# Two C products moved to later steps, the image's identity product issued before the last sums, and eight keep-busy products behind the last output products

**Profile.** The page is one execution under the profiler, slowest core; times in us unless marked ns, Lnnn a source line. Parts: engine busy times, 40 slices in busy tenths (PEclk is TensorE's granted clock), DMA queues, the critical chain, the costliest instruction groups (busy, mean ns, idle before and its releaser), DMA issues. The chain is left out here.

```text
span 544.7 us, 8781 instructions; the slowest of 8 cores (539.2 to 544.7 us)
## 1 busy us (share of the span) xinstructions
PE 480.5 (88%) x3322; PEld 220.4 (40%) x3322; DVE 424.5 (78%) x424; ACT 296.2 (54%) x561; POOL 339.0 (62%) x223
## 2 busy tenths in 40 slices
PE   5988898989988887999879886997699899998996
PEld 4342222222222222353112221342367777886883
DVE  2576999999999999999999999899444355544641
ACT  1588776684465563845765443344254338652463
POOL 5451999769958999999959999997100060000400
PEclk9999899999999999999969999999899999999898
DMA  6605974845696795899658588891060000000000
GB/s 155 167 1 120 233 167 119 210 106 144 155 197 174 177 216 149 182 196 229 157 126 181 139 169 195 207 232 39 15 229 1 1 2 2 2 1 0 3 2 14
DMA packets 22186, 65.59 MB, mean 120 GB/s; under 512 B 5072, under 2 KB 7184, under 8 KB 21888
## 3 DMA queue, kind: packets, MB, share of 16 engines
q1 hardware_dynamic: 21120, 63.38, 49.0%
q0 software_dynamic: 768, 1.57, 1.3%
q10 hardware_dynamic: 256, 0.08, 0.1%
HBM read 63.51 MB, written 1.51 MB: 119 GB/s over the span
## 5 line engine op out<-in xcount | busy, mean ns | idle before, releaser
L1059 POOL TENSOR_TENSOR m_dBx<-m_dtx,m_brep 128x1024 f32<-128x1024 f32 x95 | 222.3, 2367 | 36.5 <-DVE m_hst L1198 21.9
L823 ACT ACTIVATE m_dA<-m_dt,m_aneg 128x512 f32<-128x512 f32 x180 | 119.0, 684 | 119.3 <-DVE m_hst L1202 91.4
L1202 DVE TENSOR_TENSOR_SCAN m_hst<-m_dA,m_dBx 128x1024 f32<-128x1024 f32 x60 | 136.8, 2281 | 2.3 <-ACT m_dA L823 1.9
L506 PE MATMUL m_crep<-m_bcs,m_pickf 64*64 64x512 f32 x712 | 99.6, 633 | 33.8 <-DVE m_hst L1178 33.7
L564 PE MATMUL m_acc<-m_hst,ident 64*64 64x512 f32 (+1 forms) x768 | 124.0, 615 | 3.7 <-DVE m_hst L1178 2.5
L1178 DVE TENSOR_TENSOR m_hst<-m_hst,m_crep 128x1024 f32<-128x1024 f32 x86 | 103.0, 1197 | 4.0 <-PE m_crep L506 3.8
L1744 POOL COPY t_xw<-t_xnp 97x100 f32<-97x100 f32 (+2 forms) x66 | 15.9, 302 | 100.0 <-DVE t_xnp L1870 100.0
L564 PEld LDWEIGHTS m_acc<-m_hst,ident 64*64 64x64 f32 (+1 forms) x768 | 33.5, 138 | 82.4 <-issue 69.7
L506 PEld LDWEIGHTS m_crep<-m_bcs,m_pickf 64*64 64x64 f32 x712 | 19.3, 133 | 100.1 <-DVE m_hst L1178 80.4
L1209 DVE TENSOR_TENSOR_SCAN m_hst<-m_dA,m_hst,m_dBx 128x512 f32<-128x512 f32 x30 | 38.5, 1283 | 1.1
L1205 DVE TENSOR_TENSOR_SCAN m_hst<-m_dA,m_dBx 128x512 f32<-128x512 f32 x30 | 36.4, 1212 | 0.0
(11 more groups left out here) (266 smaller groups left out, 707.0 us busy)
## 6 DMA issues: line engine op xcount, KB each, us to landing
m_brep<-bc SPq DMA_DIRECT2D x190, 256.0 KB, 5.1
m_crow<-bc SPq DMA_DIRECT2D x20, 256.0 KB, 5.8
t_table<-in_table SPq DMA_DIRECT2D x1, 1526.0 KB, 9.4
t_table<-in_table SPq DMA_DIRECT2D x1, 1045.5 KB, 11.6
feat<-m_fe SPq DMA_DIRECT2D x4, 192.0 KB, 5.3
m_hst<-in_w_in SPq DMA_DIRECT2D x1, 672.0 KB, 5.6
m_cw<-in_convw SPq DMA_DIRECT2D x1, 672.0 KB, 6.9
m_wout<-in_wout SPq DMA_DIRECT2D x1, 576.0 KB, 7.8
```

The costliest lines, as they stand in the source:

```text
L506: return pe.matmul(dst[LO * i:LO * i + LO], pickf[rows, at, i:i + 1].broadcast_to([LO, LO]), half(bcs[rows, t, :], h), start=True, stop=True)
L823: nc.scalar.activation(dA_half(q), half(dt[:, i % DT_RING, :], h), ACT.Exp, scale=aneg[:, t, j, s:s + 1]).then_inc(dA_done, 1)
L1059: pool.tensor_tensor(dBx[:, g % B_RING, :], dtx[:, i % DTX_RING, :], brep[:, g % R_RING, :], ALU.mult).then_inc(dBx_done, 1)
L1202: dve.tensor_tensor_scan(out, dA[:, a:a + L], inp, 0.0, ALU.mult, ALU.add).then_inc(scan_done, 1)
```

**Starting point.**

- median of 3 runs: 548.46 us (548.43 to 549.62)
- profiled execution, its own time: 546.51 us
- span of its slowest core (core 2): 544.7 us
- spans of the eight cores: 539.2 to 544.7 us
- mean granted clock of the cores: 0.967 to 0.983
- busy: PE / DVE / ACT / POOL: 88% / 78% / 54% / 62%
- DVE busy from 250 to 260 us: 9.96 of 10 us
- DVE busy from 340 to 350 us: 8.11 of 10 us

**Reference program.**

```python
def step(s, inp):
    xt, dtt, bt, ct = inp
    dA = jnp.exp(dtt[:, :, None] * A)
    s = s * dA + (dtt * xt)[:, :, None] * bt[:, None, :]
    return (s, jnp.einsum('bds,bs->bd', s, ct))
...
y = ys.transpose(1, 0, 2) + xh * dsk
y = y * jax.nn.silu(z)
return jnp.einsum('bld,cd->blc', y, opw)
...
gate = jax.nn.sigmoid((row_feat + col_feat + diag_feat + anti_feat) / 4.0)
return x * gate
...
x = x + _L0_conv_ref(_gn(x), ...)   # the scans
x = x + _L1_conv_ref(_gn(x), ...)   # softmax(q k) v over 1024 pixels
x = x + _L2_conv_ref(_gn(x), ...)
x = x + _L3_conv_ref(_gn(x), ...)
```

**Change tried.** C products of steps 45 and 80 go back to VectorE, and those of steps 49 and 83 go to GpSimd. Four of the eight indirect gathers that GpSimd issues (`BACK_AT`) move from steps 80, 82, 84 and 85 to 79 to 82. The product that puts the image into PSUM through an identity is issued in step 95 between the broadcast and the sum of step 93, where it stood before the sum of step 95. Behind the last output products TensorE is given eight fp32 products of 128x256 whose results nobody reads.

```diff
-FEAT_AT, BACK_AT = {58 + 2 * n: n for n in range(KT // 2)}, {g: kt for kt, g in enumerate([69, 70, 71, 72, 80, 82, 84, 85])}
+FEAT_AT, BACK_AT = {58 + 2 * n: n for n in range(KT // 2)}, {g: kt for kt, g in enumerate([69, 70, 71, 72, 79, 80, 81, 82])}
...
-POOL_C = [34, 37, 45, 58, 61, 80, 87, 90, 93, 94]
+POOL_C = [34, 37, 49, 58, 61, 83, 87, 90, 93, 94]
...
                 replicate(g)
                 if g == 0:
                     project_z(2)
+                if g == STEPS - 1:
+                    pe.wait_ge(scan_done, STEPS - 1)
+                    pe.wait_ge(pre_done, 1)
+                    pe.matmul(img_ps[0][0:C], ident[0:C, 0:C], img, start=True, stop=False)
                 if g - 2 in DEFER:
                     total(g - 2)
...
-            pe.wait_ge(scan_done, STEPS - 1)
-            pe.wait_ge(pre_done, 1)
-            pe.matmul(img_ps[0][0:C], ident[0:C, 0:C], img, start=True, stop=False)
             total(STEPS - 1)
...
             last_tile(1, 0)
             last_tile(1, 1)
+            keep_warm(8, half(crep, 0))
```

**Effect.** New time over old: 0.9929, so faster.

| | before | after |
|---|---|---|
| median of 18 runs | 547.52 us | 543.66 us |
| ratio, 95% interval | | 0.9929, 0.9908 to 0.9949 |
| profiled execution, its own time | 546.51 us | 541.97 us |
| span of its slowest core | 544.7 us (core 2) | 540.2 us (core 2) |
| fastest core | 539.2 us | 534.3 us |

The change made the kernel 3.9 us faster (the interval allows 2.8 to 5.0 us), against a forecast of 3.9 us. The forecast started from the 548.46 us of the first three runs of the kernel before. On each side one of the 18 runs (571.65 and 570.02 us) was in a slower state of the chip; it counts in the median and not in the ratio.

What follows compares the result with a forecast made beforehand. VectorE was taken to set the pace through the scans, stopping only where TensorE is late. The terms 1.5 + 1.0 + 1.4 = 3.9 us took 548.46 to 544.6 us, range 542.6 to 547.0 us.

Steps and rivals of the forecast that it cites:

- Step 80: Scans: with its C product off GpSimd, TensorE's 3.98 us idle time goes and step 83 needs no broadcast; 1.5 us gained.
- the backlog that was to stay: Step 85: the image's products, the skip product and two totals meet there, so part of TensorE's backlog stays; 1.5 us counted.
- The last sum: Step 95: its sum waits for the 1.10 us identity product; placed before sum 93 it fits TensorE's waiting time; 1.0 us gained.
- The clock at the attention's start: Attention's start: eight keep-busy products of about 3.4 us avoid half clock, shrinking small products and 2.05 us warm-up; 1.4 us gained.
- Step 45 to 49: Scans: moving this C product changes nothing where VectorE is already full; no gain counted.
- The way of the forecast to a slower kernel: Keep-busy products at half clock hold back attention, step 85's totals open 2 us waits; about 552.9 us; slower by over 0.3%: 0.04.

**Why the prediction was right, and where a step of it missed.**

The main cause of the gain is TensorE's clock at two places where TensorE had run out of work: on a core that nothing else disturbed, about 1.7 us at step 80 and about 1.35 us at the attention's start, of 4.4 us in all. Another 1.1 us come from the order of TensorE's products at the last sum. The prediction put 3.9 us down to three terms and 3.9 us were measured (547.52 to 543.66 us; ratio 0.9929, 0.9908 to 0.9949). The terms on undisturbed cores come to 1.94 + 1.10 + 1.35 = 4.4 us, with the first counted 0.4 us too low. That the total still came out to the tenth is luck: the interval alone is 2.2 us wide, and the slowest of eight cores gained less than the terms.

**Step 80, counted at 1.5 us, measured 1.94 us.** The prediction said that the idle 3.98 us of TensorE at step 80, with the clock's fall behind them, make VectorE wait while the image's products follow, and that part of the backlog would stay. With only this product moved to step 83, and four gathers with it, the time from the scan of step 79 to the gating fell from 60.22 to 58.28 us; VectorE's waits for broadcasts there fell from 2.7 to 0.8 us. Of the backlog that was to stay, a wait of 0.41 us at step 86 is left (and one of 0.43 us at step 91, where it had been 0.10), so what would stay was counted too high. The clock is most of it: with the product left at step 80 and the idle time cut to 2.26 us by repeated broadcasts, the clock held on four cores and fell on four; the former took 58.5 us and the latter 60.2 us. That step 83 needs no broadcast, which the prediction named beside it, is worth 0.24 us, or about 0.4 us if the gathers' new places, which cost 0.2 us, are taken out (57.0 us with the old ones, 57.2 with the new).

**The last sum, counted at 1.0 us, measured 1.1 us.** With the identity product put back ahead of the sum of step 95, the same stretch was 58.27 instead of 57.18 us on the typical core and the wait before the gating 2.31 instead of 1.21 us. TensorE had a product of 1.10 us between the last data and the last sum, and an idle time of 1.12 us a moment earlier.

**The clock at the attention's start, counted at 1.4 us, measured about 1.35 us.** Without the eight keep-busy products the way from the gating to the attention's first row maximum took 16.1 to 16.6 us on seven of eight cores, with them 15.16 us on all. They were forecast to last 3.4 us and to end together with VectorE's last statistics; they lasted 3.72 us and ended 0.15 us behind them. The attention's first statistics instruction starts 0.45 us after the last one of the scans' part, where it started 0.32 us after it before the change: the products' overhang costs about 0.13 us.

**Step 45 to 49: the outcome was right, the reason was not.** The prediction said that VectorE "stops only where TensorE is late", so that this move changes nothing where VectorE is already full. In truth VectorE falls 0.7 us behind between steps 45 and 64 (65.65 us become 66.35 us up to step 65), with two new waits of 0.3 us each, one for GpSimd's product and one for a broadcast. It makes this good at the scan of step 65, which had been standing still for 2.2 us in the middle of what the profile calls busy: on core 1 of the kernel before, VectorE counts as busy for 10.00 of the 10 us from 270 to 280. That is the step that missed: a wait for GpSimd was hidden in a scan's record, and a full busy count was not all work. With the C product left at 45 the two fastest cores took the same 294.7 us from step 10 to the gating (294.6 with it at 49).

**What kept 4.4 us from showing in full.** Each core's clock also falls at places of its own. In the profiled execution after the change it fell on cores 2 and 5 at about 229 us and cost them 2.6 us by step 79; they were the slowest two (540.2 and 540.1 us, the others 534.3 to 536.4). They had been 2.2 to 3.7 us behind the other six by the scan of step 10 already, with a granted clock on core 2 of 0.76 from 60 to 70 us where core 3 had 1.00. The fall at 229 us could not be tied to the change: a fall between 215 and 235 us came on 10 of 32 cores in the four profiles with the C product of step 45 on GpSimd (none of them in the kernel before, five in the changed kernel with only this move undone) and on 2 of 32 in the four with that of step 49 there. The mean span of all eight cores depends less on such falls; over the 4 to 19 executions of each kernel it is known to 0.2 or 0.3 us. It went from 542.5 to 537.2 us, so the average core gained 5.3 us; with only the C product of step 80 and the gathers moved it was 539.9 us, with the idle time at step 80 cut instead 541.4, and the changed kernel without the keep-busy products had 539.1, with the identity product late 538.5. Where the 0.9 us beyond the three terms come from stays open. The way of the forecast to a slower kernel did not come about: TensorE stayed busy, and the clock at 1.00, through the keep-busy products.

**What to carry to other kernels.**

- Look for idle time of TensorE just ahead of dense work, not for idle time as such. The clock cost more than the missing work: behind 3.98 us of idle time a broadcast and two sums took 1.99 + 2.69 us instead of 1.09 + 1.90, which is 1.7 us more, and the engine that waits for them paid it.
- Where an in-order engine's last result waits, see whether a product with earlier inputs stands between the last data and that result, and whether there is a gap of its length ahead of it.
- Measure a change of 1 us in a kernel whose slowest core varies by several by the distance between two fixed instructions on every core; here those distances agreed within 0.1 us on most cores where the intervals of the whole time could not tell variants apart. Then see whether the mean span of all cores moves by as much.
- Compare the longest record of a group of equal instructions with its median. An engine that is busy without a gap can still be standing still inside a record.

**What the runs showed of the hardware.**

The scan of step 65 is one of six that read both inputs from SBUF (`dAx`, `dBx`), where ordinary scans read the decay from PSUM. Beside a GpSimd product that was already running, it stood still until GpSimd's run of products ended. Core 1 of the kernel before: GpSimd's three products end at 272.70; the scan starts at 270.33, and 4.52 less its usual 2.28 us is 2.24 us of standing still.

```profile
265.69 7.01 POOL L1059 TENSOR_TENSOR m_dBx<-m_dtx,m_brep 128x1024 f32<-128x1024 f32 x3
270.33 4.52 DVE L1198 TENSOR_TENSOR_SCAN m_hst<-m_dAx,m_dBx 128x1024 f32<-128x1024 f32 x1
```

Of the six scans of this kind on the same core (shortest, median and longest in ns) only this one stands out. In the other five (steps 16, 17, 31, 32 and 66) GpSimd has no product running:

```profile
L1198 DVE TENSOR_TENSOR_SCAN m_hst<-m_dAx,m_dBx x6: 2273/2282/4521, 105.6 to 277.0; 128x1024 f32<-128x1024 f32 x6
```

An ordinary scan, with its decay in PSUM, is not held up by a running product (core 2 of the kernel before):

```profile
337.26 2.34 POOL L1059 TENSOR_TENSOR m_dBx<-m_dtx,m_brep 128x1024 f32<-128x1024 f32 x1
338.23 2.28 DVE L1202 TENSOR_TENSOR_SCAN m_hst<-m_dA,m_dBx 128x1024 f32<-128x1024 f32 x1
```

Core 0 of the kernel after, where VectorE comes 0.7 us later and GpSimd ends at the same place:

```profile
265.75 6.99 POOL L1061 TENSOR_TENSOR m_dBx<-m_dtx,m_brep 128x1024 f32<-128x1024 f32 x3
271.04 3.85 DVE L1200 TENSOR_TENSOR_SCAN m_hst<-m_dAx,m_dBx 128x1024 f32<-128x1024 f32 x1
```

Core 5 of the kernel after, where VectorE was late by more and met only the end of GpSimd's work:

```profile
271.82 7.03 POOL L1061 TENSOR_TENSOR m_dBx<-m_dtx,m_brep 128x1024 f32<-128x1024 f32 x3
278.71 2.29 DVE L1200 TENSOR_TENSOR_SCAN m_hst<-m_dAx,m_dBx 128x1024 f32<-128x1024 f32 x1
```

The longest such wait came on core 0 of the changed kernel with the gathers in their old places:

```profile
270.00 6.98 POOL L1061 TENSOR_TENSOR m_dBx<-m_dtx,m_brep 128x1024 f32<-128x1024 f32 x3
272.93 6.20 DVE L1200 TENSOR_TENSOR_SCAN m_hst<-m_dAx,m_dBx 128x1024 f32<-128x1024 f32 x1
```

The scan's record lasts 4.52 to 4.58 us on the eight cores before, 3.81 to 3.93 us on six cores after and 2.28 to 2.29 us on the other two, but on all sixteen it ends 2.14 to 2.17 us after GpSimd's last product. No run here took the scan's SBUF input away, so the cause is read from these rows and was not tried. The Trainium skill, page "SBUF — State Buffer", section "Who interferes with whom", has the rule: a VectorE instruction with two SBUF inputs contends with a GpSimd instruction that reads SBUF, because its second input comes through the read interface that the two engines share; the shared ports are an exclusive lock, and the order of issue decides which engine blocks. The traces agree that VectorE blocks fully, with 4.52 against 2.28 us. The last rows show one thing more: GpSimd's third product began about 1.7 us behind the start of the scan's record and still ran first, so the scan that was standing still did not get its turn between two products of GpSimd that followed each other without a gap.

The same idle time doesn't always lower the clock. With 2.26 us of it at the same instruction the clock fell on four cores and held on four, and the cores that kept it gained 1.7 us. The 3.98 us of the kernel before lowered it on all eight.
